# Normalise step of the three plain layer norms on GpSimd in place of VectorE

## The diff under test

The step "norm" leaves VectorE's list. GpSimd gets two steps per tile right behind the power: "shift", -(mean * rstd) for one column, and "norm", x * rstd + shift, for the 128x128 tile. The arithmetic of VectorE's step was (x - mean) * rstd. The layer norm inside attention ("inner") has no normalise step and is as before, apart from its place among GpSimd's steps.

```diff
@@ -69,27 +69,27 @@
     turned.inner.3 high.ln3.0 tanh.back.0 high.ln3.3 tanh.back.3
 """
 VECTOR_ORDER = """
-    stats.ln1.0 aggr.ln1.0 stats.ln1.1 stats.ln1.2 aggr.ln1.1 norm.ln1.0 stats.ln1.3 aggr.ln1.3 norm.ln1.1 low.ln1.0
-    norm.ln1.3 low.ln1.1 aggr.ln1.2 bkv_high.0 bkv_low.0 bq_scaled.0 norm.ln1.2 low.ln1.3 gated.front.0 gated.front.1
+    stats.ln1.0 aggr.ln1.0 stats.ln1.1 stats.ln1.2 aggr.ln1.1 stats.ln1.3 aggr.ln1.3 low.ln1.0
+    low.ln1.1 aggr.ln1.2 bkv_high.0 bkv_low.0 bq_scaled.0 low.ln1.3 gated.front.0 gated.front.1
     hmul.front.1.0 gated.front.3 hmul.front.3.0 hmul.front.0.0 residual.front.1 stats.ln2.1 aggr.ln2.1 low.ln1.2
-    residual.front.3 stats.ln2.3 residual.front.0 aggr.ln2.3 norm.ln2.1 stats.ln2.0 aggr.ln2.0 gated.front.2 hmul.front.2.0
-    norm.ln2.0 norm.ln2.3 k_low.1 q_low.1 residual.front.2 stats.ln2.2 aggr.ln2.2 v_diag.1 k_low.0 q_low.0 v_diag.0 norm.ln2.2
+    residual.front.3 stats.ln2.3 residual.front.0 aggr.ln2.3 stats.ln2.0 aggr.ln2.0 gated.front.2 hmul.front.2.0
+    k_low.1 q_low.1 residual.front.2 stats.ln2.2 aggr.ln2.2 v_diag.1 k_low.0 q_low.0 v_diag.0
     wo_g.0 q_low.3 bo_all.0 k_low.3 rmax.1.0 v_diag.3 rmax.1.3 q_low.2 rmax.1.2 k_low.2 rmax.1.5 rmax.1.6 rmax.1.1 rmax.1.7
     rmax.1.4 m_all.1 rmax.2.0 rmax.2.2 rmax.2.3 rmax.2.5 rmax.2.1 rmax.2.4 rmax.2.7 rmax.2.8 rmax.2.9 rmax.2.6 rmax.2.10
     rmax.2.11 m_all.2 wo_centred.0 rmax.3.0 rmax.0.2 rmax.0.1 rmax.0.0 rmax.0.3 rmax.3.1 rmax.3.2 v_diag.2 rmax.3.3 rmax.3.4
     rmax.3.5 rmax.3.8 rmax.3.9 rmax.3.10 rmax.3.6 rmax.3.11 rmax.3.12 rmax.3.13 rmax.3.15 rmax.3.7 rmax.3.14 m_all.3 recip.1
     attend.1 stats.inner.1 aggr.inner.1 recip.2 attend.2 stats.inner.2 x_att.1 stats.ln3.1 aggr.ln3.1 aggr.inner.2 recip.0
-    attend.0 stats.inner.0 aggr.inner.0 x_att.2 stats.ln3.2 x_att.0 stats.ln3.0 aggr.ln3.0 aggr.ln3.2 norm.ln3.1 norm.ln3.2
-    low.ln3.1 norm.ln3.0 low.ln3.2 recip.3 attend.3 stats.inner.3 aggr.inner.3 gated.back.1 low.ln3.0 x_att.3 stats.ln3.3
-    aggr.ln3.3 hmul.back.1.0 gated.back.0 norm.ln3.3 gated.back.2 low.ln3.3 hmul.back.2.0 residual.back.1 hmul.back.0.0
+    attend.0 stats.inner.0 aggr.inner.0 x_att.2 stats.ln3.2 x_att.0 stats.ln3.0 aggr.ln3.0 aggr.ln3.2
+    low.ln3.1 low.ln3.2 recip.3 attend.3 stats.inner.3 aggr.inner.3 gated.back.1 low.ln3.0 x_att.3 stats.ln3.3
+    aggr.ln3.3 hmul.back.1.0 gated.back.0 gated.back.2 low.ln3.3 hmul.back.2.0 residual.back.1 hmul.back.0.0
     gated.back.3 hmul.back.3.0 hmul.back.3.1 residual.back.2 residual.back.0 residual.back.3
 """
 POOL_ORDER = """
-    var_eps.ln1.0 power.ln1.0 var_eps.ln1.1 power.ln1.1 var_eps.ln1.3 power.ln1.3 spread.0 var_eps.ln1.2 power.ln1.2 spread.1
-    var_eps.ln2.1 power.ln2.1 var_eps.ln2.3 power.ln2.3 var_eps.ln2.0 power.ln2.0 k_diag.1 var_eps.ln2.2 power.ln2.2 k_diag.0
+    var_eps.ln1.0 power.ln1.0 shift.ln1.0 norm.ln1.0 var_eps.ln1.1 power.ln1.1 shift.ln1.1 norm.ln1.1 var_eps.ln1.3 power.ln1.3 shift.ln1.3 norm.ln1.3 spread.0 var_eps.ln1.2 power.ln1.2 shift.ln1.2 norm.ln1.2 spread.1
+    var_eps.ln2.1 power.ln2.1 shift.ln2.1 norm.ln2.1 var_eps.ln2.3 power.ln2.3 shift.ln2.3 norm.ln2.3 var_eps.ln2.0 power.ln2.0 shift.ln2.0 norm.ln2.0 k_diag.1 var_eps.ln2.2 power.ln2.2 shift.ln2.2 norm.ln2.2 k_diag.0
     carry.1 k_diag.3 carry.2 carry.0 k_diag.2 carry.3 var_eps.inner.1 power.inner.1 var_eps.inner.2 power.inner.2
-    var_eps.ln3.1 var_eps.inner.0 power.ln3.1 power.inner.0 var_eps.ln3.2 power.ln3.2 var_eps.ln3.0 power.ln3.0
-    var_eps.inner.3 power.inner.3 var_eps.ln3.3 power.ln3.3
+    var_eps.ln3.1 var_eps.inner.0 power.ln3.1 shift.ln3.1 norm.ln3.1 power.inner.0 var_eps.ln3.2 power.ln3.2 shift.ln3.2 norm.ln3.2 var_eps.ln3.0 power.ln3.0 shift.ln3.0 norm.ln3.0
+    var_eps.inner.3 power.inner.3 var_eps.ln3.3 power.ln3.3 shift.ln3.3 norm.ln3.3
 """
 
 
@@ -205,7 +205,7 @@
         source = {"ln1": lambda i: x_in[i], "ln2": lambda i: x_front[:, i, :], "inner": lambda i: attended[:, i, :],
                   "ln3": lambda i: x_att[:, i, :]}
         ln = {name: dict(bn=sb(f"{name}_bn", [TILES, 6]), mv=sb(f"{name}_mv", [TILES, 2]), var=sb(f"{name}_var", [TILES]),
-                         rstd=sb(f"{name}_rstd", [TILES]), xn=sb(f"{name}_xn", [TILES, D])) for name in source}
+                         rstd=sb(f"{name}_rstd", [TILES]), shift=sb(f"{name}_shift", [TILES]), xn=sb(f"{name}_xn", [TILES, D])) for name in source}
 
         high, low = ({n: sb(f"{n}_{part}", [TILES, P], F16) for n in ("ln1", "ln3")} for part in ("high", "low"))
         turned = {n: sb(f"{n}_turned", [TILES, P]) for n in ("ln2", "inner")}
@@ -556,12 +556,6 @@
                 dve.wait_ge(*after("stats", name, i))
                 return v.bn_aggr(ln[name]["mv"][:, i, :], ln[name]["bn"][:, i, :])
 
-            def norm(name, i):
-                L = ln[name]
-                dve.wait_ge(*after("power", name, i))
-                return v.tensor_scalar(L["xn"][:, i, :], source[name](i), L["mv"][:, i, 0:1], L["rstd"][:, i:i + 1],
-                                       ALU.subtract, ALU.mult)
-
             def low_(name, i):
                 dve.wait_ge(*after("high", name, i))
                 return v.tensor_tensor(low[name][:, i, :], bank("turn", name, i)[:, 0:P], high[name][:, i, :], ALU.subtract)
@@ -633,7 +627,7 @@
                                               in1=x_mid[:, i, :], op0=ALU.mult, op1=ALU.add)
 
             run = dict(bq_scaled=bq_scaled, bkv_high=bkv_high, bkv_low=bkv_low, wo_g=wo_g_, wo_centred=wo_centred_, bo_all=bo_all_, stats=stats, aggr=aggr,
-                       norm=norm, low=low_, gated=gated, hmul=hmul, residual=residual, q_low=q_low, k_low=k_low,
+                       low=low_, gated=gated, hmul=hmul, residual=residual, q_low=q_low, k_low=k_low,
                        v_diag=v_diag_, rmax=rmax, m_all=m_all_, recip=recip, attend=attend, x_att=x_att_)
             for kind, *which in VECTOR:
                 run[kind](*which).then_inc(done[kind], 1)
@@ -652,6 +646,17 @@
             def power(name, i):
                 pool.wait_ge(*after("var_eps", name, i))
                 return g_.tensor_tensor(ln[name]["rstd"][:, i:i + 1], ln[name]["var"][:, i:i + 1], neg_half[:, :], ALU.pow)
+
+            def shift(name, i):
+                L = ln[name]
+                pool.wait_ge(*after("power", name, i))
+                return g_.tensor_scalar(L["shift"][:, i:i + 1], L["mv"][:, i, 0:1], L["rstd"][:, i:i + 1], -1.0, ALU.mult, ALU.mult)
+
+            def norm(name, i):
+                L = ln[name]
+                pool.wait_ge(*after("shift", name, i))
+                return g_.tensor_scalar(L["xn"][:, i, :], source[name](i), L["rstd"][:, i:i + 1], L["shift"][:, i:i + 1],
+                                        ALU.mult, ALU.add)
 
             def spread_(n):
 
@@ -680,7 +685,7 @@
                 pool.wait_ge(*after("bo_all", 0))
                 return g_.tensor_tensor(x_mid[:, i, :], x_front[:, i, :], bo_all[:, :], ALU.add)
 
-            run = dict(spread=spread_, k_diag=k_diag_, var_eps=var_eps, power=power, carry=carry)
+            run = dict(shift=shift, norm=norm, spread=spread_, k_diag=k_diag_, var_eps=var_eps, power=power, carry=carry)
             for kind, *which in POOL:
                 run[kind](*which).then_inc(done[kind], 1)
```

## The program it belongs to

```python
def _layernorm(x, eps=1e-05):
    return (x - mean(x)) / sqrt(var(x) + eps)

def ffn(x, w_gate, w_up, w_down):          # weights are integers / 127
    h = silu(x @ w_gate.T) * (x @ w_up.T)
    return h @ w_down.T

x = x + 0.5 * ffn(_layernorm(x))           # x: (8, 512, 128), hidden 384      "ln1", "front"
x = x + attention(_layernorm(x))           # causal, 16 query heads, 4 kv heads of 8,   "ln2"
                                           # layer norm with gain and bias ("inner"), then Wo
x = x + 0.5 * ffn(_layernorm(x))           #                                    "ln3", "back"
```

## The kernel as it stood

| | |
|---|---|
| time, median of 3 runs | 75.26 us (74.78 to 75.58) |
| span of the profiled execution, slowest core | 74.1 us |
| spans of the 8 cores | 72.1 to 74.1 us |
| mean granted TensorE clock of the cores | 0.998 to 1.000 |
| TensorE (PE) busy | 62.8 us, 85% |
| VectorE (DVE) busy | 53.6 us, 72% |
| ScalarE (ACT) busy | 39.6 us, 53% |
| GpSimd (POOL) busy | 21.1 us, 29% |

### One profiled run, no edit

How to read it: one execution, slowest core, us unless ns; L and a number is a source line. 1 busy time by engine, 2 the same in 40 slices (tenths; PEclk the granted TensorE clock), 3 DMA queues, 4 the chain that set the end, 5 groups by cost and what they waited for, 6 DMA issues and landing times.

```text
span 74.1 us, 1876 instructions; the slowest of 8 cores (72.1 to 74.1 us)
## 1 busy us (share of the span) xinstructions
PE 62.8 (85%) x704; PEld 43.3 (58%) x704; DVE 53.6 (72%) x151; ACT 39.6 (53%) x93; POOL 21.1 (29%) x53
## 2 busy tenths in 40 slices
PE   3122949999898999999999999998999999968970
PEld 0000829998787676535574536575655786845950
DVE  1264279667877999999989889996686521978960
ACT  6004437013258735764838759559699995521200
POOL 7165500043489589000000000001266620232000
PEclk9999999999999999999999999999999999999999
DMA  0959810000000000000000000000000000000112
GB/s 8 205 141 286 239 77 0 0 0 0 0 4 9 0 0 4 4 0 9 0 0 0 0 0 9 0 0 0 9 0 0 0 9 0 0 0 0 42 31 78
DMA packets 1593, 2.16 MB, mean 29 GB/s; under 512 B 176, under 2 KB 1072, under 8 KB 1584
## 3 DMA queue, kind: packets, MB, share of 16 engines
q1 hardware_dynamic: 1584, 2.03, 11.1%
HBM read 1.77 MB, written 0.26 MB: 27 GB/s over the span
## 4 chain that ended last, share of the span: by engine, by line
PE 58%; DVE 14%; DMA 10%; ACT 8%; issue 3%; SPq 2%; POOL 1%; DVEq 0%
PE banks L289 55%; DMA params<-packed 10%; DVE m_part L608 7%; ACT probs L505 6%; PE banks L315 3%; PE banks L430 1%; SPq L264 1%; DVE attended L624 1%; POOL inner_rstd L654 1%; DVE back_hu L579 1%; DVE ln_low L567 1%; DVE rden L619 1%; ACT ln_turned L469 1%; ACT ln_high L465 1%; SPq L269 1%
## 5 line engine op out<-in xcount | busy, mean ns | idle before, releaser
L505 ACT ACTIVATE probs<-banks 128x512 f32<-128x512 f32 x36 | 19.5, 606 | 5.5 <-PE banks L289 5.4
L608 DVE TENSOR_REDUCE m_part<-banks 128x4 f16<-128x512 f32 (+3 forms) x36 | 20.6, 620 | 0.9 <-PE banks L289 0.6
L289 PE MATMUL banks<-k_diag,q_rows 128*128 128x512 f16 (+3 forms) x40 | 11.6, 349 | 0.1
L289 PE MATMUL banks<-q_rows,k_diag 128*128 128x512 f16 (+1 forms) x40 | 11.4, 359 | 0.1
L289 PE MATMUL banks<-probs,v_diag 128*32 128x128 f32 (+1 forms) x320 | 11.2, 267 | 0.1
L289 PE MATMUL banks<-ln_high,wgu_s 128*128 128x128 f16 x48 | 8.1, 252 | 2.8 <-DVE ln_low L567 1.4
L289 PEld LDWEIGHTS banks<-probs,v_diag 128*32 128x32 f32 x320 | 7.3, 109 | 4.2 <-issue 2.2
L650 POOL TENSOR_SCALAR inner_var<-inner_mv 128x1 f32<-128x1 f32 x4 | 0.9, 218 | 28.6 <-DVE inner_mv L557 28.5
L289 PE MATMUL banks<-ln_low,wgu_s 128*128 128x128 f16 x48 | 8.1, 254 | 0.0
L289 PEld LDWEIGHTS banks<-ln_high,wgu_s 128*128 128x128 f16 x48 | 5.5, 115 | 4.2 <-ACT wgu_s L449 1.5
L289 PE MATMUL banks<-masks_b 128*128 128x128 bf16 (+1 forms) x32 | 7.4, 246 | 0.0
(11 more groups left out here) (81 smaller groups left out, 102.0 us busy)
## 6 DMA issues: line engine op xcount, KB each, us to landing
wgu_i<-wgu SPq DMA_DIRECT2D x1, 384.0 KB, 5.0
params<-packed SPq DMA_DIRECT2D x1, 352.5 KB, 7.4
params<-packed SPq DMA_DIRECT2D x1, 320.5 KB, 7.1
params<-packed SPq DMA_DIRECT2D x1, 256.0 KB, 2.8
out<-y SPq DMA_DIRECT2D x4, 64.0 KB, 1.6
wd_i<-wd SPq DMA_DIRECT2D x1, 192.0 KB, 6.0
params<-packed SPq DMA_DIRECT2D x1, 160.0 KB, 7.0
params<-packed SPq DMA_DIRECT2D x1, 64.0 KB, 1.9
```

The lines of the kernel that those rows point to most:

```text
L289: return mm(ps, w, x, start=start, stop=True, skip_group_check=True)
L505: return activate(probs[i][:, e, :], bank("logits", i, e), ACT.Exp)
L608: return v.tensor_reduce(o, bank("scores", i, c)[:, 0:ROWS * (z - a)].rearrange("p (a u b k) -> p a b u k", a=PAIRS, b=IN_PAIR, k=KB), AX. ...
```

## Forecast, written ahead of the run

The prediction took the kernel to be bound, where the change acts, by an ordered hand-over between engines, not one engine's total. Its terms, -0.2 + 1.4 + 0.3, gave +1.5 us: 76.8 us, range 75.7 to 78.2.

## Measured

New time over old: 1.056, so slower.

The changed kernel took 79.31 us (78.90 to 79.81) against 75.58 us (74.78 to 75.97) for the kernel before on the same chip: ratio 1.056, 95% interval 1.046 to 1.066, or 3.7 us slower.

What follows compares the result with a forecast made beforehand.

Steps and rivals of the forecast that it cites:

- First layer norm: Fourth tile's normalise step leaves VectorE, where it stood ahead of a step TensorE waits for: 0.2 us back.
- Second layer norm, up to tile 0's transpose: Tile 3's shift and normalise step ahead of tile 0's power, tile 0's behind it: transpose 1.1 us later, TensorE waiting.
- From that transpose to the scores: Last tile's pair stands ahead of tile 0's key expansion, which the first scores need: scores begin about 1.4 us later.
- Behind the scores: From the scores on TensorE and VectorE are both packed, so nothing takes the 1.4 us delay back.
- Third layer norm: Only the last tile counts: through GpSimd its transpose comes about 0.3 us later.
- The strongest way to the other side: GpSimd steps near 0.25 us, slack swallows tile 0's delay, VectorE's row-maximum stage starts earlier: 74.5 us; faster by over 1%: 0.06.

## Afterwards

### Why the prediction was wrong

The prediction said 76.8 us with a range of 75.7 to 78.2, so 1.5 us slower; measured were 79.31 us, 3.7 us slower. The direction and the place were right, the size was less than half of what was measured.

**Main cause.** GpSimd works its list in order, and in the second layer norm it is busy without a gap. With shift and normalise step it holds each tile 1.87 us in place of 0.85, and tiles 1, 3 and 0 go through it ahead of the transpose that TensorE needs next. TensorE waits 1.63 us for it, and 1.06 us more for the key expansion that stands behind tile 2's pair of shift and normalise step. A kernel with all normalise steps left on VectorE, in which GpSimd did the second layer norm's shift and normalise step into a spare tile, was about as slow (ratio 1.032, 1.028 to 1.037) as one that really moved that layer norm (1.032, 1.025 to 1.039). Moving the first and the third alone cost 0.6% (0.1 to 1.0). So most of the loss is occupancy of GpSimd in the second layer norm. The Trainium skill, "TensorE: Matmul & The Clock Gate", Part 1, calls GpSimd's queue strictly first in, first out. The trace agrees: no variance step of a tile passes the pair of the tile ahead of it.

**First layer norm: 0.2 us back, predicted. Not seen.** The prediction took a step off VectorE ahead of one that TensorE waits for. The last transpose of the first layer norm came at 14.2 us in the median core before, and at 14.35 and 14.15 in two profiles after. The cores of the one execution before lie between 13.65 and 14.47 there, so 0.2 us could not be told from their spread; no gain shows.

**Second layer norm, up to tile 0's transpose: 1.1 us predicted, 2.3 us measured in the median core** (0.5 up to tile 1's transpose, 1.8 from there to tile 0's). This is the step that failed. The prediction had tile 3's pair delay tile 0's power and tile 0's own pair come behind it. It had two faults.

- The pair was sized 0.7 us and takes 0.89 us (0.26 + 0.45 and two gaps of 0.09). The shift was taken to be as short as the variance step, 0.22, and the normalise step was estimated at 0.37.
- Two pairs were counted, tile 3's and tile 0's, and tile 1's was left out. The rows came from the slowest core of the kernel before, and that core was not like the others. There GpSimd sat idle 1.28 us between tile 1's power and tile 3's variance step (17.80), so there was room for tile 1's pair. In core 0 that idle time was 0.33 us, less than the pair's 0.89: tile 1's pair delays its own transpose and everything behind it. The slowest core was late for a reason outside the change: the twelve matmuls of the front feed-forward ahead of this stretch took 2.61 us there and 1.65 us in core 0. Its slack was taken for the kernel's.

The lines of core 0 add up to the measured size. From tile 1's variance step to tile 3's it is now 1.87 us for 1.20, from tile 3's to tile 0's 1.87 for 0.85, and from the end of tile 0's power to its transpose 0.96 for 0.44: 0.67 + 1.02 + 0.52 = 2.2 us.

**From that transpose to the scores: 0.3 us more, predicted (1.1 to 1.4); 0.76 us measured.** The mechanism was right, tile 2's pair ahead of the key expansion. It was the same size fault, a pair of 0.89 us of which little was hidden.

**Behind the scores: nothing comes back, predicted.** Nearly so: 39.14 us for 39.34, so 0.2 us of some 3 came back. It is not VectorE's relief: with the second layer norm alone moved, so that VectorE kept its steps of the third, the stretch was 39.15 us, and with the first and the third moved it was 39.34 as before. It comes with later scores; why is not shown.

**Third layer norm: 0.3 us predicted, 0.55 us measured.** Right tile, right mechanism. From the end of the power to the transpose went 0.97 us, where it had been 0.43 with VectorE's step. The prediction had this term too small as well.

**TensorE's clock: not in the prediction.** In the changed kernel one to three of eight cores fell to half the granted clock (1.2 of 2.4 GHz) behind the 1.63 us wait, and from tile 0's transpose to the scores they took 5.8 to 6.0 us in place of 5.3. The time is that of the slowest core, and that was a core with the dip in each execution. With three matmuls on zeros in the wait no core showed the dip (lowest mean granted clock 0.991, against 0.978 with it), and the time was 78.71 us where the changed kernel on that chip took 79.15, with intervals that overlap. The Trainium skill, "TensorE: Matmul & The Clock Gate", Part 1, has the same two levels, the lower for an idle engine, and says that the window over which the chip looks runs freely. That would fit that only some cores are caught, with the same wait of 1.63 to 1.65 us in all; no run here tests it.

**The strongest way to the other side** assumed steps near 0.25 us on GpSimd and a VectorE that turns its relief into an earlier row-maximum stage. VectorE is busy 3.0 us less, but its stage starts when the first scores are there, and those wait for GpSimd.

What stays open: the second layer norm alone (1.032) and the first and third alone (1.006) sum to less than the whole (1.056 and 1.051 on other chips). The stretches between the marks of the median core add up (2.9 and 0.55 us against 3.43); whether the rest lies in the chips or in the slowest cores is not shown.

### What to carry to other kernels

An engine that is 29% busy can be full where it matters: look at the stretch, count every instruction that an in-order list puts ahead of the one that is waited for, and count it in a core that is typical, not only in the slowest. Work moved to such an engine cost here about its length for each tile that queued ahead, 0.7 to 1.0 us a tile. When it must go there, its place in the list counts as its length does: putting the shift and normalise step of a tile that is wanted later (tile 3) behind those of the tile that TensorE waits for (tile 0) took 1.0 us off the stretch in which TensorE waits.

### What the runs showed of the hardware

- Two forms of the same tensor_scalar step differ in length on GpSimd. On 128x128 float32 with two per-partition scalars, multiply and add took 0.45 us, subtract and multiply 0.81 us. VectorE did the latter in 0.34 us. The Trainium skill, "GPSIMD Engine Reference", section 4.1, has one-input operations roughly at line rate on GpSimd: 0.45 against 0.34 us is near that, 0.81 us is not.
- One-column steps on GpSimd: 0.22 us for an addition of a constant, 0.26 us for two multiplications, by a column and by a constant. Which of the two differences makes the 0.04 us is not shown.
- A wait of 1.63 us of TensorE between stretches of dense work was followed by a fall of the granted clock to 0.50 in one to three of eight cores in every execution; with GpSimd's steps a little shorter the wait was 1.43 us, and two of eight cores fell in the profiled execution. With a wait of 0.63 us, or with the long one filled with matmuls on zeros down to 0.99 us, no core fell in the profiled execution, and in the other three no core's mean was below 0.991 (0.978 with a fall).
